# First attention of a two-block transformer: two heads in the 128 rows, one list of work for both batches

**Trace summary.** One profiled execution on the slowest core, in us unless ns is written; L12 is line 12 of the kernel. 1 busy time (PEld: TensorE's weight loads), 2 busy tenths in 40 slices (PEclk: granted clock), 3 DMA queues, 4 the chain that ended last, 5 costly groups with the idle time before them and its releaser, 6 DMA issues.

```text
span 1731.0 us, 28592 instructions
## 1 busy us (share of the span) xinstructions
PE 1561.9 (90%) x8970; PEld 1219.4 (70%) x8970; DVE 1096.5 (63%) x2931; ACT 890.0 (51%) x1923; POOL 78.3 (5%) x70
## 2 busy tenths in 40 slices
PE   3338999789999899999889999999998998999998
PEld 3235555465554788888767777778787777888887
DVE  7967666357664454355588878877887885333333
ACT  5522666535666232332267767777776774323322
POOL 3330000010000100002300000000000000000000
PEclk9555999968999999999989999999999999999999
DMA  6440000000000400000000000000000004000000
GB/s 221 161 198 0 2 1 2 2 2 1 1 1 1 161 1 1 0 0 0 12 1 1 1 2 1 1 1 1 1 0 1 1 1 195 1 13 12 0 12 12
DMA packets 19968, 44.40 MB, mean 26 GB/s; under 512 B 7552, under 2 KB 17408, under 8 KB 18304
## 3 DMA queue, kind: packets, MB, share of 16 engines
q1 hardware_dynamic: 19840, 42.96, 6.7%
HBM read 27.23 MB, written 15.73 MB: 25 GB/s over the span
## 4 chain that ended last, share of the span: by engine, by line
PE 68%; DVE 17%; issue 9%; ACT 5%; DVEq 1%; POOL 0%; ACTq 0%; POOLq 0%
PE ps L1224 9%; PE ps L1226 9%; PE ps L1225 9%; PE ps L1287 5%; PE ps L1303 4%; PE ps L1316 4%; PE ps L1171 4%; PE ps L1488 4%; PE ps L1381 3%; PE ps L1380 3%; PE ps L1378 3%; PE ps L1461 3%; ACT prb L686 3%; DVE nmax L887 2%; PE ps L1452 2%
## 5 line engine op out<-in xcount | busy, mean ns | idle before, releaser
L887 DVE TENSOR_REDUCE nmax<-ps 128x1 f32<-128x512 f32 (+3 forms) x304 | 192.6, 660 | 102.2 <-PE ps L1290 68.7
L960 DVE TENSOR_TENSOR prod<-gel,ps 128x512 f32<-128x512 f32 x128 | 88.0, 687 | 209.1 <-PE ps L1226 207.6
L591 ACT ACTIVATE prob<-ps 128x1024 f32<-128x1024 f32 (+1 forms) x192 | 152.0, 812 | 96.4 <-PE ps L1306 68.8
L519 ACT ACTIVATE inh<-prod 128x512 fp32r<-128x512 f32 x128 | 80.8, 631 | 218.5 <-DVE prod L960 218.5
L1287 PE MATMUL ps<-kTa,qTa 128*128 128x512 f32 (+3 forms) x384 | 162.1, 471 | 9.1 <-DVE nmax L887 6.0
L686 ACT ACTIVATE prb<-prb,nmb 128x192 f32<-128x192 f32 x256 | 113.3, 444 | 109.9 <-DVE nmb L1121 109.9
L620 ACT ACTIVATE gel<-ps 128x512 f32<-128x512 f32 x128 | 76.3, 596 | 158.8 <-PE ps L1226 158.7
L963 DVE TENSOR_TENSOR inl<-prod,inh 128x512 fp32r<-128x512 f32 x128 | 92.6, 723 | 89.3 <-ACT inh L519 89.3
L1381 PE MATMUL ps<-wdh,inh 128*128 128x256 f32 x512 | 144.8, 283 | 0.0
L1380 PE MATMUL ps<-wdl,inh 128*128 128x256 f32 x512 | 144.7, 283 | 0.0
L1378 PE MATMUL ps<-wdh,inl 128*128 128x256 f32 x512 | 144.4, 282 | 0.0
(11 more groups left out here) (228 smaller groups left out, 3622.9 us busy)
## 6 DMA issues: line engine op xcount, KB each, us to landing
wb_keep<-wTs SPq DMA_DIRECT2D x1, 5120.0 KB, 19.2
wTb<-wb_keep SPq DMA_DIRECT2D x1, 5120.0 KB, 18.3
wqr<-L_attn_b_wq SPq DMA_DIRECT2D x1, 2048.0 KB, 11.1
wor<-L_attn_b_wo SPq DMA_DIRECT2D x1, 2048.0 KB, 14.7
X<-L_attn_a_x SPq DMA_DIRECT2D x1, 2048.0 KB, 10.3
wd_keep<-wdl SPq DMA_DIRECT2D x1, 2048.0 KB, 6.3
wd_keep<-wdh SPq DMA_DIRECT2D x1, 2048.0 KB, 10.8
wlow_keep<-wgl SPq DMA_DIRECT2D x1, 2048.0 KB, 15.2
```

The costliest lines, as they stand in the source:

```text
L591: act.activation(prob[:, step % 2, 2 * v:2 * v + 2, 0:w], ps[:, 3 + 2 * v:5 + 2 * v, 0:w], ACT.Exp)\
L887: dve.tensor_reduce(nmax[:, i, half, h0:h0 + nh], ps[:, 1 + n % 2, 0:nh * w].rearrange("p (h k) -> p h k", h=nh), AX.X, ALU.max, negate=Tr ...
```

**Old kernel.**

- time, median of 3 runs: 1739.66 us (1737.29 to 1740.16)
- profiled execution, its own time: 1732.75 us
- span of its trace: 1731.0 us
- mean granted clock of TensorE: 0.943 of full speed
- busy: PE, DVE, ACT, POOL: 1561.9, 1096.5, 890.0, 78.3 us
- chain that ended last: PE, DVE, issue, ACT: 68%, 17%, 9%, 5%

**Reference program.**

```python
def attn_a(x, Wq, Wk, Wv, Wo, bo):          # x: (2, 1024, 256), 16 heads of 16, one k and v for all heads
    q = (x @ Wq).reshape(Bsz, Tlen, H, D)
    k = x @ Wk
    v = x @ Wv
    scores = jnp.einsum('bihd,bjd->bhij', q, k) / jnp.sqrt(jnp.float32(D))
    causal = jnp.arange(Tlen)[None, :] <= jnp.arange(Tlen)[:, None]
    scores = jnp.where(causal, scores, -jnp.inf)
    attn = jax.nn.softmax(scores, axis=-1)
    out = jnp.einsum('bhij,bjd->bihd', attn, v).reshape(Bsz, Tlen, C)
    return out @ Wo + bo

x = x + attn_a(layernorm(x), ...)
x = x + ffn(layernorm(x), ...)
x = x + attn_b(layernorm(x), ...)
x = x + ffn(layernorm(x), ...)
```

**Change tried.**

- A head takes 64 rows in place of 128, and two heads share a tile of 128 rows: high q, high q, low q, and in rows 48 and 49 the negative maximum. So qTa holds pairs of heads, T transposes two heads by one product, and M and S contract over rows 0 to 63 or 64 to 127.
- The maximum is written into qpad itself, and R transposes the pairs again with it, with a copy of 128 rows; the separate tile qm and its four copies of 32 rows by ACT are gone.
- The loop over the batches is gone. PLAN is one list over 8 units (2 batches x 4 quads). The projection of batch 1 (items N, X, Q, KP, B, P, K) stands in the list among the exponentials of unit 3, and the output projection of batch 0 (A, Y) among those of unit 4.
- The causal block in the pass for the probabilities is no product of PE any more: after the exponential, POOL writes zeros above the diagonal of `prob` (affine_select), and V waits for it. In the pass for the maxima it stays a product with the identity.
- POOL, and not DVE, writes the parts of q into qpad (P).
- kpad and kTa lie in the room of wdl, so all of wdl, not half, comes back from DRAM before the first feed-forward stage, in four transfers.

```diff
-    plan = maxima(0)
-    for q in range(1, QUADS + 1):
-        items = maxima(q) if q < QUADS else []
+    plan = project(0) + maxima(0)
+    for u in range(UNITS):
+        items = maxima(u + 1) if u + 1 < UNITS else []
+        late = []
+        if u % QUADS == QUADS - 1 and u + 1 < UNITS:
+            items = project(u // QUADS + 1) + items
+        if u % QUADS == 0 and u:
+            late = output(u // QUADS - 1, 0) + output(u // QUADS - 1, 1)
...
+            while items and (done < goal - 1e-9 or n == EXPS - 1):
+                done += cost(items[0])
                 plan.append(items.pop(0))
+            if n >= R1_AT + 2 and late:
+                plan.append(late.pop(0))
...
-        qpad = sb("qpad", [P, TB, 4, P], F32R, mid)
-        qTa = sb("qTa", [P, 2, 4, T], F32R, mid)
+        qpad = sb("qpad", [P, 2, TB, 4, HALF], F32R, mid)
+        qTa = sb("qTa", [P, 2, 2, T], F32R, mid)
...
+                elif kind == "P":          # POOL
+                    qs = qkv[:, b, :, q * 64:(q + 1) * 64].rearrange("p t (h d) -> p t h d", h=4)
+                    qp = qpad[:, u % 2, :, :, :]
+                    pool.tensor_copy(qp[:, :, :, 0:DA], qs).then_inc(sem("q_high"), 1)
+                    pool.tensor_copy(qp[:, :, :, DA:2 * DA], qs)
+                    pool.tensor_tensor(qp[:, :, :, 48:50], zero, zero, ALU.subtract)
+                    pool.wait_ge(sem("q_high"), u + 1)
+                    pool.tensor_tensor(qp[:, :, :, 32:48], qs, qp[:, :, :, 0:DA].bitcast(F32), ALU.subtract)\
+                        .then_inc(sem("q_pad"), 1)
+                elif item in MASKED:       # POOL
+                    pool.wait_ge(sem("exp"), u * EXPS + n + 1)
+                    near = prob[:, step % 2, 2 * v:2 * v + 2, 0:P]
+                    pool.affine_select(out=near, in_=near, compare_op=ALU.is_ge, fill=0.0, base=0,
+                                       pattern=[[0, 2], [1, P]], channel_multiplier=-1).then_inc(sem("masked"), 1)
...
-                        for h in range(4):     # ACT, item R
-                            last = act.activation(qTa[0:32, q % 2, h, n * C:(n + 1) * C], TP[0][32 * h:32 * h + 32, :], ACT.Copy)
+                    copy(qTa[:, u % 2, p, half * C:(half + 1) * C], TP[0], "q_ready")
...
-                            last = pe.matmul(bk, kTa[:, j * P:(j + 1) * P], qTa[:, q % 2, 2 * v + h, cc * C + w0:(cc + 1) * C],
-                                             start=True, stop=True)
-                            if j >= CT * cc:
-                                last = pe.matmul(bk[:, 0:P], identb[:, :], causalT[:, :], start=False, stop=True,
-                                                 skip_group_check=True)
+                    for hh in range(2):    # PE, item S
+                        o = bank(3 + 2 * v + hh, "exp", u * EXPS + n + 1)
+                        hs = slice(HALF * hh, HALF * (hh + 1))
+                        last = pe.matmul(o[:, 0:C - w0], kTa[hs, u // QUADS, j * P:(j + 1) * P],
+                                         qTa[hs, u % 2, v, cc * C + w0:(cc + 1) * C], start=True, stop=True)
...
+                    if j >= CT * cc:       # PE, item V
+                        pe.wait_ge(sem("masked"), MASKED["S", u, 2 * n + 1])
```

More of the change, by code:

```diff
@@ L50 @@
 RSQRT_SEED = float(0x5F3759DF)
-POOL_CONST = 12
+POOL_CONST = 10
 STEPS = CT + TB
 EXPS = 2 * STEPS
[L55 to L62, removed]
-def attention_plan():
-    def maxima(q):
-        items = [("T", q, 0), ("T", q, 1)] if q == 0 else []
+MAXES = []
@@ new lines, with max_width, project, maxima @@
+for i in range(TB):
+    for half in range(i // CT + 1):
+        w = min(C, (i + 1) * P - half * C)
+        MAXES += [(i, half, hh, pairs) for pairs in ([(0, 1)] if 2 * w <= C else [(0,), (1,)]) for hh in range(2)]
+def max_width(n):
+    i, half, hh, pairs = MAXES[n]
+    w = min(C, (i + 1) * P - half * C)
+    return w, half * C + w == (i + 1) * P
+MAX_STEPS = [1] * len(MAXES)
+UNITS = B * QUADS
+R1_AT, LEAD = 4, 1.0
+def attention_plan():
+    def project(b):
+        items = []
+        for a in range(2):
+            items += [("L", b, a)] if b == 0 else []
+            items += [("N", b, a), ("X", b, a)] + [("Q", b, a, t) for t in range(CT)]
+        return items + [("B", b), ("KP", b), ("P", b * QUADS), ("K", b, 0), ("K", b, 1)]
+    def maxima(u):
+        items = [("T", u, 0)] if u % QUADS == 0 else []
@@ L76, in maxima @@
         for i in range(TB):
-            if 1 <= i < TB - 1:
-                items.append(("T", q, i + 1))
-            units = [("M", q, n) for n, m in enumerate(MAXES) if m[0] == i]
+            if i % 2 == 0 and i < TB - 2:
+                items.append(("T", u, i // 2 + 1))
+            units = [("M", u, n) for n, m in enumerate(MAXES) if m[0] == i]
             if i == CT:
[L81 to L87, removed]
+                units[2:2] = [("R", u, 0, 0), ("R", u, 0, 1)] + ([("P", u + 1)] if u % QUADS == 0 else [])
@@ L88, in maxima @@
+            if i == TB - 1 and u % QUADS < QUADS - 1:
+                units.insert(4, ("T", u + 1, 0))
             items += units
-            if i in (CT - 1, TB - 1):
-                items.append(("F", q, i // CT))
-        return items
-    plan = maxima(0)
-    for q in range(1, QUADS + 1):
-        items = maxima(q) if q < QUADS else []
-        widths = [C - P * max(0, step - CT * (step >= CT) - CT * (step >= CT)) for step in range(STEPS) for v in range(2)]
-        units, done = sum(i[0] == "M" for i in items), 0
+            if i % CT == CT - 1:
+                items.append(("F", u, i // CT))
@@ new lines, in maxima, with output, cost @@
+        return items
+    def output(b, a):
+        return [("A", b, a, 0), ("A", b, a, 1)] + [("Y", b, a, t) for t in range(CT)]
+    def cost(item):
+        if item[0] == "M":
+            return 0.1 + len(MAXES[item[2]][3]) * max_width(item[2])[0] / 960
+        return {"N": 1.7, "X": 1.6, "Q": 0.5, "KP": 1.2, "K": 0.6, "F": 0.6}.get(item[0], 0.2)
+    widths = [C - P * max(0, step - CT * (step >= CT) - CT * (step >= CT)) for step in range(STEPS) for v in range(2)]
+    times = [0.1 + 2 * w / 960 for w in widths]
@@ L99, in attention_plan @@
+    plan = project(0) + maxima(0)
[6 more added lines that the diff above has]
+            late = output(u // QUADS - 1, 0) + output(u // QUADS - 1, 1)
+        total, done = sum(cost(i) for i in items), 0.0
         for n in range(EXPS):
             step, v = divmod(n, 2)
-            plan.append(("S", q - 1, n))
@@ L102, in attention_plan @@
-            if n == 2 and q >= 2:
-                plan.append(("O", q - 2, 1))
+            plan.append(("S", u, n))
+            if n == 2 and u:
+                plan.append(("O", u - 1, 1))
             if n == R1_AT:
-                plan.append(("R", q - 1, 1))
-            goal = LEAD + units * sum(widths[:n + 1]) / sum(widths)
+                plan.append(("R", u, 1, 0))
+            if n == R1_AT + 1:
+                plan.append(("R", u, 1, 1))
+                if u % QUADS < QUADS - 2:
+                    plan.append(("P", u + 2))
@@ L108, in attention_plan @@
+            if u in (1, UNITS - 2) and n in (6, 14):
+                plan.append(("L", 1 if u == 1 else 2, n // 8))
+            if u == UNITS - 1 and n == 12:
+                plan.append(("N", 2, 0))
+            goal = LEAD + total * sum(times[:n + 1]) / sum(times)
             while items and (done < goal - 1e-9 or n == EXPS - 1):
-                done += items[0][0] == "M"
+                done += cost(items[0])
                 plan.append(items.pop(0))
+            if n >= R1_AT + 2 and late:
+                plan.append(late.pop(0))
@@ new lines, in attention_plan, with counts @@
+        assert not late
+        plan += [("V", u, STEPS - 1), ("C", u, 1)]
+    plan.append(("O", UNITS - 1, 1))
+    return plan + output(B - 1, 0) + output(B - 1, 1)
+PLAN = attention_plan()
+def counts(of):
+    total, at = 0, {}
+    for item in PLAN:
+        if of(item):
+            total += of(item)
+            at[item] = total
+    return at
+TURNED = counts(lambda i: i[0] in "TR")
+MAXED = counts(lambda i: MAX_STEPS[i[2]] if i[0] == "M" else 0)
+MASKED = counts(lambda i: i[0] == "S" and (i[2] // 2 < CT or i[2] // 2 >= 2 * CT))
@@ L205, in build @@
         late = ExitStack()
-        sb("before", [P, NT // 2, E], F32, late)
         kpad = sb("kpad", [P, TB, P], F32, late)
+        kTa = sb("kTa", [P, B, T], F32R, late)
         OT = sb("OT", [P, C], F32, late)
@@ L380, in _ @@
             sp.wait_ge(sem("x_updated"), FROM + DONE_A)
-            sp.dma_start(wdl[:, NT // 2:, :].rearrange("p a b -> p (a b)").bitcast(F32),
-                         wd_keep[:, NT * E + NT // 2 * E:]).then_inc(sem("wdl_back"), 16)
+            for q in range(4):
+                w = NT // 4 * E
+                sp.dma_start(wdl[:, q * NT // 4:(q + 1) * NT // 4, :].rearrange("p a b -> p (a b)").bitcast(F32),
```

(173 more changed lines are left out.)

329 lines of the change are left out of this document (113 added, 216 removed).

**Effect.** Run time went up by 7.0%.

The changed kernel takes 1858.13 us (median of 4 runs, 1854.84 to 1869.24), the kernel before 1738.47 us (median of 4). The ratio is 1.0701, with a 95% interval from 1.0652 to 1.0749: slower by 120 us, where 63 us less had been forecast. The profiled execution took 1854.84 us, its span is 1853.1 us.

What follows compares the result with a forecast made beforehand. The prediction took PE's order of items to bound the attention stage. From 1740 us it subtracted 37 for the seam between the batches and 28 for seven units at 4 us each, giving 1675 us, range 1648 to 1710.

Steps and rivals of the forecast that it cites:

- a unit takes 43.7 us: Mixed unit of attention, maxima and exponentials of two quads: 43.7 us, with PE busy for 43.2.
- 512 columns are recorded at 446 ns: Products of 512 columns in S: duration of 446 ns, taken from the kernel before.
- the two heads lie in separate rows: In S, two heads in separate rows may run side by side; little gain was counted.
- The strongest way to the slower side: V's 8 mask waits a unit cost 2 us each, projection stalls 20 us: about 1780 us; chance of slower 0.05.
- Four us a unit from fewer products and copies: Attention units: fewer causal products on PE and ACT copies save net 4 us over seven units, 28 us.
- the 2.5 taken: Each unit: 32 fewer causal products on PE, at 80 ns of the queue each, save 2.5 us.
- The seam between the batches: Between the batches: 102 us become one mixed unit of 43.7 plus 21 for projection and output, saving 37 us.
- 21 had been estimated: Projection and output pushed into two other units: 8.9 us of PE for output, 12 estimated for projection.

**Why the prediction was wrong.**

**The main cause.** The new layout puts a head's queries and keys in 64 of TensorE's 128 rows, and with such products the granted clock of attention A fell from 0.94 to 0.64 (means from 165 us to the stage's end), that is from nearly always 2.4 GHz to mostly 1.2 GHz. Two runs show it from both sides. The changed kernel with its products at full height again (one head's half of the keys filled with zeros, order, masks and waits as changed) took 1747.6 us in place of 1858.1, at a mean clock of 0.93. The kernel before with nothing changed but 64 rows in place of 128 (which leaves out the low part of the queries) took 2034 us in place of 1736, at 0.81. PE was not idle when the clock fell: in the changed kernel it was busy for 474.6 of the 529 us that the stage took from 165 us on. And the height by itself cost the changed kernel little where the clock stayed: half a unit at a clock of 0.99 took 30.4 us with 64 rows and 29.6 with 128, while another half that was at 0.50 with 64 rows took 37.0 us, and 24.9 with 128.

Not all products of 64 rows cost the clock. In the pass for the probabilities the two heads lie in different halves of the rows and run side by side; the last unit, which has no maxima, took 24.5 us at the full clock. With the causal products put back between the two heads it took 41.2 us at 0.67. In the pass for the maxima each product has only one half of the rows, and nothing runs beside it. Whether it is the unused rows or the gaps at each change between 64 and 128 rows that lower the clock stays open: every edit changed both. Heads side by side in the maxima too were not tried.

The Trainium skill, "TensorE: Matmul & The Clock Gate", Part 1, ties the clock to how busy PE has been recently. In this trace a PE that the profile shows 90% busy lost its clock, so its busy time alone does not tell the level. The Trainium skill says in Part 3 of the same page that products in different row groups run concurrently. The trace agrees: a pair of 512 columns at 64 rows ended 0.79 us after it began, as long as one such product took at the same clock.

**The step of the prediction that failed** is a silent one: PE's work at 64 rows was priced at the durations and the clock of 128 rows, without a reason. The sum took all durations of PE from the rows of the kernel before, "a unit takes 43.7 us" and "512 columns are recorded at 446 ns", and let them hold at 64 rows. The prediction mentioned that the two heads lie in separate rows, and asked only whether they would overlap. They do; the price was elsewhere. With the clock at 0.64, a mixed unit (the maxima of four heads among the exponentials of the four before) took 59 to 71 us, where 43.7 had been taken. The same product of 512 columns was recorded at 675 ns.

**The strongest way to the slower side, as I named it**, was that the products with the values wait 2 us for each of POOL's masks, which was to give about 1780 us. That sum was wrong in itself: 8 waits of 2 us in 8 units and the 20 us of stalls in the projection, added to 1675, give 1823. It did not come about either: a mask took 0.41 us, PE's products with the values waited 3.4 us for masks in the whole stage (4.9 at full height), and putting the causal block back on PE made the kernel slower, by 123 us at 64 rows and by 7 us (within the intervals) at full height.

**The terms, at full height, where the clock is nearly that of before.** Of the 65 us forecast none arrived in sum; in the trace attention A ends 13 us later than before (591.9 against 578.9 us). A unit is the work of four heads of one batch, counted from 0 to 7:

- Four us a unit from fewer products and copies. PE's busy time in a mixed unit did fall, from 42.4 to 39.0 us, and ACT's from 27.6 to 24.1, but the unit took 44.3 us against 42.9. (More went than was counted: transposing two heads at once also halves the first transposes of the queries and their copies, so PE has 40 products less a unit, not 32, and ACT 8 copies in place of 16.) With the causal products back on PE the unit took 45.9, so 32 products were worth 1.6 us and not the 2.5 taken, and only against the new order. What DVE, ACT and the order add to it was not taken apart further.
- The seam between the batches. From the end of unit 2 to the end of unit 4 the full-height kernel took 132.3 us and the kernel before 146.0: 13.7 us gained, not 37. Two plain mixed units of 43.7 us are 87.4, so projection and output among other work cost about 45 us, where 21 had been estimated. In the trace PE stands for 5.5 us in one piece there, for the keys in kpad: DVE's four writes of them last 5.4 us, most of that while POOL adds the bias to X for 4.5 us. In the kernel before such a write took 0.22 us.
- The moments of the layer norms were not in the sum at all. The one list puts two of them into unit 1 and two into unit 6, among maxima that need DVE. Unit 1 took 54.8 us against 43.7 before and unit 6 took 53.5 against 42.9, together 22 us lost. Moving those of unit 6 into the last unit took unit 6 to 44.2 us.

So two errors stand on one another: with the clock kept by full height the change was 0.7% slower (within the 2% that counts as the same), not 3.7% faster; at 64 rows it was 7% slower.

**What to carry to other kernels.**

When a change halves the rows of a matmul, allow in the sum for half the clock, and read the granted clock of the stretch before anything else. A profile in which PE is busier with fewer instructions says it at once. If a layout leaves rows free and the clock falls, fill them with zeros and contract over the whole height: here that alone took back 110 of 120 us.

Where small products of different height must alternate, keep those of one height together, and let two of half the height run side by side where the layout allows it. And work that is moved into a denser stretch is charged to the engine that is short there: VectorE's 7.7 us of statistics cost nothing in a unit without maxima and 9.3 us in one with them.

**What the runs showed of the hardware.**

- The granted clock fell with the rows of the products, though PE was busy for 90% of the stage. Rows filled with zeros served as full ones: the full-height kernel has half of its keys' rows at zero and kept 0.91 from 165 us on, against 0.64. It also came by degrees in the kernel before: 0.94, then 0.91 with one pass at 64 rows and 0.81 with both (means over the whole kernel).
- In the last unit, which has no maxima, 64-row products kept the full clock where two ran side by side (24.5 us at 1.00), and lost it where they ran one at a time: 41.2 us at 0.67 in the changed kernel with causal products between them, 41.3 us at 0.71 in the kernel before with its probabilities at 64 rows. In that last kernel three of the units with maxima of 128 rows among them had the full clock (one of them for 49.2 us), two others were at 0.63 and 0.85.
- A 64-row product between full-height ones cost 0.23 us more than one of 128 rows, at 2.4 GHz (0.53 against 0.30 us from start to start, with a causal product between).
- Two products in different halves of the rows ran side by side, also at 1.2 GHz, and one full-height product between them ended that: 1.89 us for a pair with its two causal products (0.43 us of it theirs), against 0.60 us without.
- A write of DVE of 128 elements a partition took 0.22 us in the kernel before and up to 3.82 us in the kernel after, while an addition of 4.5 us on POOL was under way; it ended 0.1 us after POOL's did. That POOL's instruction is the cause was not tried.
- Open: behind attention A the changed kernel's trace is 7 us longer than that of the kernel before and the trace with moved moments 15 us. The clock has more short falls there (down to 0.89 in a window of 45 us, against 0.96 before). The three traces with masks on POOL take 1159 to 1167 us behind attention A and the five without 1152 to 1158, but no run tells why.
